# A mixture-of-experts tower: half 1's projections ahead of the last router chunks of half 0, the table matmul inside half 1's router, and low parts redistributed

**Profile.** One profiled execution on the slowest core, in us unless ns is written; L12 is line 12 of the kernel. 1 busy time (PEld: TensorE's weight loads), 2 busy tenths in 40 slices (PEclk: granted clock), 3 DMA queues, 4 the chain that ended last, 5 costly groups with the idle time before them and its releaser, 6 DMA issues.

```text
span 245.8 us, 4442 instructions
## 1 busy us (share of the span) xinstructions
PE 215.2 (88%) x1235; PEld 177.3 (72%) x1237; DVE 132.6 (54%) x309; ACT 108.2 (44%) x197; POOL 98.5 (40%) x108
## 2 busy tenths in 40 slices
PE   8999998699917993599999999999999999999920
PEld 3678556567504871487899999999999999999920
DVE  2665765611788029868965554555455455554400
ACT  4693554736256460316134444343444444444400
POOL 0000988465783029810446444433333444222240
PEclk9999999889975899599999999999999999999985
DMA  6999914990094001000004322212222222211121
GB/s 190 323 338 396 411 52 154 355 362 7 8 334 171 0 0 43 24 21 1 24 21 67 64 31 33 35 31 41 43 43 43 43 43 43 21 21 23 23 22 21
DMA packets 15883, 24.13 MB, mean 98 GB/s; under 512 B 1568, under 2 KB 12064, under 8 KB 15744
## 3 DMA queue, kind: packets, MB, share of 16 engines
q1 hardware_dynamic: 12080, 18.99, 22.3%
q0 software_dynamic: 3648, 4.98, 12.8%
q10 hardware_dynamic: 144, 0.01, 0.0%
HBM read 19.26 MB, written 4.72 MB: 98 GB/s over the span
## 4 chain that ended last, share of the span: by engine, by line
PE 74%; DVE 9%; DMA 5%; ACT 4%; POOL 2%; issue 2%; DVEq 1%; SPq 1%; POOLq 0%
PE bank L967 14%; PE bank L968 13%; PE bank L969 13%; PE bank L1210 6%; PE bank L1057 5%; DMA out_rows<-y_w,scatter_idx 3%; PE bank L1022 3%; DVE lg L707 2%; PE bank L987 2%; PE bank L1093 2%; PE bank L988 2%; PE bank L1072 2%; PE bank L982 2%; PE bank L1094 2%; ACT xn L415 2%
## 5 line engine op out<-in xcount | busy, mean ns | idle before, releaser
L361 POOL DMA_INDIRECT out_rows<-y_w,scatter_idx x19 | 30.3, 1592 | 65.4 <-ACT y_w L517 58.8
L967 PE MATMUL bank<-w2e_hi,hT_hi 128*128 x152 | 44.5, 293 | 0.1
L969 PE MATMUL bank<-w2e_hi,hT_lo 128*128 x152 | 43.0, 283 | 0.0
L968 PE MATMUL bank<-w2e_lo,hT_hi 128*128 x152 | 43.0, 283 | 0.0
L895 DVE TENSOR_TENSOR hpre<-bank,be_bc 128x512 f32<-128x512 f32 x38 | 26.1, 691 | 28.8 <-PE bank L969 27.5
L967 PE MATMUL bank<-w1e_hi,xg_hi 128*128 x76 | 31.2, 411 | 6.2 <-DVE xg_lo L558 6.2
L558 DVE TENSOR_TENSOR hT_lo<-hT_raw,hT_hi 128x512 fp32r<-128x512 f32 x38 | 26.1, 692 | 16.4 <-ACT hT_hi L510 16.4
L330 POOL DMA_INDIRECT xg<-xn_rows,gather_idx x19 | 20.0, 1051 | 28.4 <-DVE scatter_idx L771 15.0
L968 PE MATMUL bank<-w1e_lo,xg_hi 128*128 x76 | 30.4, 399 | 0.0
L969 PE MATMUL bank<-w1e_hi,xg_lo 128*128 x76 | 30.2, 397 | 0.0
L967 PEld LDWEIGHTS bank<-w2e_hi,hT_hi 128*128 128x128 f32 x152 | 29.1, 192 | 0.2 <-issue 0.2
(11 more groups left out here) (180 smaller groups left out, 363.8 us busy)
## 6 DMA issues: line engine op xcount, KB each, us to landing
w1e_raw<-in_we SPq DMA_DIRECT2D x4, 1024.0 KB, 12.1
w2e_raw<-in_we SPq DMA_DIRECT2D x4, 1024.0 KB, 9.2
x_raw<-in_xT SPq DMA_DIRECT2D x12, 256.0 KB, 4.9
be_bc<-in_be SPq DMA_DIRECT2D x1, 2048.0 KB, 7.9
out_rows<-h SPq DMA_DIRECT2D x2, 512.0 KB, 6.8
xn_rows<-xn SPq DMA_DIRECT2D x2, 512.0 KB, 5.8
w_raw<-in_w SPq DMA_DIRECT2D x6, 128.0 KB, 4.6
rw_raw<-in_rw SPq DMA_DIRECT2D x1, 512.0 KB, 6.0
```

Source lines behind the costliest of these rows:

```text
L361: nc.gpsimd.indirect_dma_start(out=out[:, :], out_offset=bass.IndirectOffsetOnAxis(ap=scatter_idx[:, j:j + 1], axis=0), in_=y_w[:, j % 2, ...
L967: T.matmul(dst, st_hi, mv_hi, start=first, stop=False)
L968: T.matmul(dst, st_hi, mv_lo, start=False, stop=False)
L969: return T.matmul(dst, st_lo, mv_hi, start=False, stop=last)
```

**Old kernel.**

| | us |
|---|---|
| time, median of 3 runs (lowest, highest) | 249.23 (248.18, 249.40) |
| the profiled execution's own time | 247.59 |
| its span in the profile | 245.8 |
| TensorE busy | 215.2 (88%) |
| VectorE busy | 132.6 (54%) |
| ScalarE busy | 108.2 (44%) |
| GpSimd busy | 98.5 (40%) |

**Reference program.**

```python
h = silu(patches @ W1 + b1) @ W2 + b2
x = layernorm(h)
h = h + sigmoid(x @ gate_w.T + gate_b) * exclusive_scan(decay, x @ B_w.T @ C_w.T)
x = layernorm(h)
probs = softmax(gelu(x @ rW1 + rb1) @ rW2 + rb2)       # the router, 4 experts
weights, chosen = top_k(probs, 2)
for e in range(4):                                     # tokens not chosen weigh 0
    h = h + (gelu(x @ We1[e] + be1[e]) @ We2[e] + be2[e]) * combine_w[e]
```

**Modification.** On TensorE, projections 4 to 7 and the block sums of half 1 come ahead of `router(2)` and `router(3)`, and the banks are assigned anew; the table matmul stands between `logits(5)` and `router(7)`; there are other counts of warm-up matmuls in other places. On VectorE, `shifts(0)` comes ahead of `embedded(1)`, `residual(3)`, `deviation(1)` and `shifts(1)` ahead of `choose(0)`, and `xg_low(0, 0)` ahead of `choose(1)`; the low parts of expert 1's w2e move to it from GpSimd, which keeps experts 0 and 2. On GpSimd, rw1's low parts come after those of four w1e pieces. On ScalarE the high parts are in another order, and `xg_high(0, 0)` comes ahead of the loading of the Exp table. The diff without the declarations of semaphores:

```diff
@@ -224,11 +225,11 @@
     def bf(ap):
         return ap.bitcast(f32)
 
-    PB = (4, 5, 6, 7, 2, 3, 7, 1)
+    PB = (4, 5, 6, 7, 2, 3, 6, 7)
     SB = (0, 1, 4, 5)
     T1B = ((0, 1), (4, 5))
     T2B = ((0, 1), (2, 3))
-    RB = (6, 7, 1, 6, 6, 7, 1, 4)
+    RB = (6, 7, 1, 2, 6, 7, 1, 4)
     FULL = range(4, 18)
 
     with nc.Block() as block:
@@ -290,33 +291,36 @@
                 ins.then_inc(w1e_ok, 1)
 
             def w2e_low(e, part):
-                pool.wait_ge(w2e_hi_ok, 2 * e + part + 1)
+                pool.wait_ge(w2e_hi_ok if e == 0 else w2e_2_hi_ok, part + 1)
                 for hc in range(4 * part, 4 * part + 4):
                     ins = nc.gpsimd.tensor_tensor(w2e_lo[:, e, hc], w2e_raw[:, e, hc], bf(w2e_hi[:, e, hc]), ALU.subtract)
-                ins.then_inc(w2e_ok, 1)
-
-            pool.wait_ge(cst_in, 32)
-            inverse_deviation(0)
-            pool.wait_ge(rw1_hi_ok, 1)
-            for c in range(DC):
+                ins.then_inc(w2e_pool_ok, 1)
+
+            def rw1_low(c):
+
+                pool.wait_ge(rw1_hi_ok, 1)
                 for q in range(2):
                     s = slice(q * R // 2, (q + 1) * R // 2)
                     ins = nc.gpsimd.tensor_tensor(rw1_lo[:, c, s], rw1_raw[:, c, s], bf(rw1_hi[:, c, s]), ALU.subtract)
-            ins.then_inc(rw1_ok, 1)
+                ins.then_inc(rw1_ok, 1)
+
+            pool.wait_ge(cst_in, 32)
+            inverse_deviation(0)
             w1e_low(0, 0)
             w1e_low(0, 1)
             w1e_low(1, 0)
+            w1e_low(1, 1)
+            rw1_low(0)
             inverse_deviation(1)
-            w1e_low(1, 1)
-            inverse_deviation(2)
+            rw1_low(1)
             w1e_low(2, 0)
             w1e_low(2, 1)
+            inverse_deviation(2)
             w1e_low(3, 0)
             w1e_low(3, 1)
             w2e_low(0, 0)
             w2e_low(0, 1)
             inverse_deviation(3)
-            w2e_low(1, 0)
 
             pool.wait_ge(idx_a_ok, 1)
             pool.wait_ge(xn_stored[0], 16)
@@ -334,7 +338,6 @@
 
             gather(0)
             gather(1)
-            w2e_low(1, 1)
             w2e_low(2, 0)
             gather(2)
             w2e_low(2, 1)
@@ -408,6 +411,12 @@
                 act.wait_ge(gate_in_ok, g + 1)
                 nc.scalar.activation(gate[:, g, :], bank[PB[g]][:, 0:D], ACT.Tanh, scale=0.5).then_inc(gate_ok, 1)
 
+            def w2e_high_2(part):
+
+                s = slice(4 * part, 4 * part + 4)
+                act.wait_ge(w2e_in[2], 16)
+                hi_part(w2e_hi[:, 2, s], w2e_raw[:, 2, s], w2e_2_hi_ok)
+
             def normalise(k):
 
                 act.wait_ge(shift_ok, k + 1)
@@ -446,58 +455,60 @@
             for k in range(2, KC):
                 x_high(1, k)
             hT1_copy(0)
+            w1e_high(0, 0)
+            w1e_high(0, 1)
+            gates(0)
+            gates(1)
+            w1e_high(1, 0)
+            gates(2)
+            w1e_high(1, 1)
+            gates(3)
+            w1e_high(2, 0)
             act.wait_ge(mid_in, 32)
             hi_part(rw1_hi[:, :, :], rw1_raw[:, :, :], rw1_hi_ok)
-            w1e_high(0, 0)
-            gates(0)
-            gates(1)
-            w1e_high(0, 1)
-            gates(2)
-            gates(3)
-            w1e_high(1, 0)
-            w1e_high(1, 1)
             silu(1, 0)
             silu(1, 1)
             table(2, ACT.Gelu)
             normalise(0)
-            w1e_high(2, 0)
+            w1e_high(2, 1)
             xT_high(0)
             hT1_copy(1)
-            w1e_high(2, 1)
             router(0)
+            w1e_high(3, 0)
+            router(1)
+            w1e_high(3, 1)
+            w2e_high(0, 0)
             gates(4)
-            router(1)
-            w1e_high(3, 0)
+            w2e_high(0, 1)
             gates(5)
+            w2e_high(1, 0)
+            gates(6)
+            w2e_high(1, 1)
+            gates(7)
             router(2)
-            w1e_high(3, 1)
+            w2e_high_2(0)
             router(3)
-            gates(6)
-            w2e_high(0, 0)
-            gates(7)
-            w2e_high(0, 1)
-            w2e_high(1, 0)
-            w2e_high(1, 1)
+            w2e_high_2(1)
             normalise(1)
-            w2e_high(2, 0)
+            w2e_high(3, 0)
             xT_high(1)
+            w2e_high(3, 1)
             router(4)
             router(5)
-            w2e_high(2, 1)
             router(6)
             router(7)
-            w2e_high(3, 0)
-            w2e_high(3, 1)
+            for k in range(2):
+                act.wait_ge(h2_stored[k], 16)
+
+            def xg_high(j, par):
+
+                act.wait_ge(xgT_done, j + 1)
+                hi_part(xg_hi[:, par], bank[3][:, 0:D].rearrange("p (c t) -> p c t", c=DC), xg_hi_ok)
+
+            xg_high(0, 0)
             table(3, ACT.Exp)
             act.wait_ge(shifted_ok, 2)
             nc.scalar.activation(ex[:, :, :], lg[:, :, :], ACT.Exp).then_inc(exp_ok, 1)
-            for k in range(2):
-                act.wait_ge(h2_stored[k], 16)
-
-            def xg_high(j, par):
-
-                act.wait_ge(xgT_done, j + 1)
-                hi_part(xg_hi[:, par], bank[3][:, 0:D].rearrange("p (c t) -> p c t", c=DC), xg_hi_ok)
 
             def gelu(j, par, first):
@@ -523,7 +534,6 @@
                 gelu(i - 1, 1 - par, False)
                 weigh(i - 2, par, False)
 
-            xg_high(0, 0)
             table(4, ACT.Gelu)
             xg_high(1, 1)
             xg_high(2, 0)
@@ -663,12 +673,27 @@
             residual(1)
             dve.wait_ge(h2_ok, 2)
             deviation(0)
+            shifts(0)
             embedded(1)
-            shifts(0)
             deviation(1)
             xT_low(0)
             project(4)
             project(5)
+            project(6)
+            residual(2)
+            project(7)
+
+            def w2e_low(e, part, n):
+                s = slice(4 * part, 4 * part + 4)
+                dve.wait_ge(w2e_hi_ok, n)
+                lo_part(w2e_lo[:, e, s], w2e_raw[:, e, s], w2e_hi[:, e, s], w2e_dve_ok)
+
+            w2e_low(1, 0, 3)
+            residual(3)
+            dve.wait_ge(h2_ok, 4)
+            deviation(1)
+            w2e_low(1, 1, 4)
+            shifts(1)
 
             def mark(ins):
                 steps[0] += 1
@@ -862,23 +887,14 @@
                 V.scalar_tensor_tensor(scatter_idx[:, NA:NTP], tab[:, 0, NA:NTP], -1.0, padz[:, NA:NTP], ALU.add,
                                        ALU.add).then_inc(idx_ok, 1)
 
-            project(6)
             choose(0)
             count_up(0, mask_a_ok)
-            residual(2)
-            project(7)
-            residual(3)
-            dve.wait_ge(h2_ok, 4)
-            deviation(1)
             first_positions()
-            shifts(1)
+            xT_low(1)
             first_slots()
-            xT_low(1)
             first_tiles()
-            for part in range(2):
-                s = slice(4 * part, 4 * part + 4)
-                dve.wait_ge(w2e_hi_ok, 2 * (E - 1) + part + 1)
-                lo_part(w2e_lo[:, E - 1, s], w2e_raw[:, E - 1, s], w2e_hi[:, E - 1, s], w2e_last_ok)
+            w2e_low(3, 0, 5)
+            w2e_low(3, 1, 6)
             dve.wait_ge(be_in, 32)
             dve.wait_ge(emap_a_ok, 1)
             dve.wait_ge(xn_stored[1], 16)
@@ -923,9 +939,9 @@
 
 
             e0, e1 = expert_of(0), expert_of(1)
+            xg_low(0, 0)
             choose(1)
             count_up(1, mask_ok)
-            xg_low(0, 0)
             second_weights()
             evacuate(0, 0, True, e0, lambda: xg_low(1, 1))
             second_starts()
@@ -1051,8 +1067,7 @@
                 if g == 2:
                     pe.wait_ge(pt_ok, 1)
                 if g >= 6:
-                    pe.wait_ge(gate_ok, 4)
-                    pe.wait_ge(rh_ok, g - 4)
+                    pe.wait_ge(rh_ok, g - 5)
                 for c in range(DC):
                     ins = T.matmul(bank[PB[g]][:, :], hT1[:, k, c, rows(g % 4)], wcat[:, c, :], start=c == 0,
                                    stop=c == DC - 1)
@@ -1080,11 +1095,9 @@
                 pe.wait_ge(xT_hi_ok, DC * (k + 1))
                 if n == 0:
                     pe.wait_ge(gate_ok, 4)
-                    pe.wait_ge(rw1_ok, 1)
+                    pe.wait_ge(rw1_ok, DC)
                 if n == 3:
-                    pe.wait_ge(rh_ok, 1)
-                if n == 4:
-                    pe.wait_ge(rh_ok, 4)
+                    pe.wait_ge(gate_ok, 5)
                 o = slice(rc * P, (rc + 1) * P)
                 dst = bank[RB[n]][:, :]
                 if n == 2:
@@ -1118,43 +1131,45 @@
             sum_up(1)
             embed(1, 4)
             embed(1, 5)
+            pe.wait_ge(gate_ok, 4)
+            keep_warm(3, 7)
             second_layer(1)
             transpose_xn(0)
             transpose_h(1)
             router(0)
             router(1)
             project(4)
+            project(5)
+            project(6)
+            sum_up(2)
```

(62 more changed lines are left out.)

**Estimate beforehand.** Ahead of the experts, a serial chain between engines was taken to bound the kernel; gains of 8.5, 5.5 and 5 us make 19, less 2 given back: 17 us, so 232 us, range 226 to 240.

**Outcome.** The kernel now needs 6.2% less time.

The changed kernel took 233.66 us (median of 4 runs, 232.13 to 236.05) beside 248.70 us for the kernel before: ratio 0.938, 95% interval 0.931 to 0.946. Timed again, nothing edited, it took 232.56 us beside 248.56: ratio 0.937 (0.933 to 0.940), which is 15.7 us at a time before of 248.6. The medians are over all executions and the ratios over the fast ones, which leave out what is over 1.5% above the fastest of the same kernel (236.05 here), so a ratio does not follow exactly from the two medians.

The account below looks back on a forecast made before the run.

Parts of the forecast that it names:

- The shift ahead of half 1's embedding gives 2 us.: Half 0: shifts(0) no longer behind embedded(1), xn ready when TensorE wants it, router 0 some 2 us earlier.
- With the projections ahead of the router chunks, half 1's xn comes 8.5 us earlier in all.: Project 4 to half 1's xn: about 15 us instead of 21.5; xn near 65.3 instead of 73.80, 8.5 us earlier.
- The lengths that the forecast lists from project 4 to xn: Four projections of 1.75 us, two block sums of 0.9, one router chunk of 1.4, residual to low part 5.5.
- One low part of 1.2 us on this path.: Project 4 to half 1's xn: one low part, counted with residual, statistics and rstd in 5.5 us.
- The table matmul ahead of router 7 gives 5.5 us.: Half 1's xn to indices: 16.6 us becomes about 11 with router 7, logits 6 and warm-up behind the table; 5.5 us.
- the "about 11" us: Time from half 1's xn to the indices expected after the change, against 16.6 us before.
- The first tile's split ahead of half 1's choosing, and half of the low parts gone, give 5 us, of which 2 are lost again between the expert tiles.: Indices to first expert matmul: 10.9 us falls to about 5.5, giving 5 us; choosing moved between expert tiles returns 2.
- The strongest way to the other side: Expert tiles: moved low parts and routing stall each other, all lead lost, 252 us; called unlikely, slower given 0.03.
- the 2 us allowed for it: Between expert tiles: 2 us given back because half 1's choosing, 2.1 us without the stall, moves there on loaded VectorE.

**Why the prediction was right.**

The forecast was 232 us (226 to 240), 17 us less; it measured 233.7 and, timed again, 232.6, about 15.7 us less. Stated outright: the main cause is that TensorE waits far less ahead of half 1's router and ahead of the first expert tile (its idle time in the span fell from 30.6 to 17.6 us), because three serial stretches in front of the expert tiles became shorter. By the trace of the second timing, half 1's normalised rows (xn) start 7.7 us earlier (73.80 to 66.14), the row indices come 4.2 us sooner after them (16.56 to 12.40 us), and from the indices to the second table it takes 3.4 us less (32.17 to 28.73). Together 15.3 of the 15.4 us of the span; behind the second table both kernels take the same 123.1 to 123.3 us. In the slowest execution of the same code, whose span fell by 11.6 us only, the three were 5.9, 2.5 and 3.2 us.

Undone one by one, the parts give a like sum: 2.5 us for the shift, 5.9 for the order of the projections, and 8.6 for the table together with what stands behind it, 17.0 beside 15.7.

- "The shift ahead of half 1's embedding gives 2 us." Right: project 4 starts 2.05 us earlier. With that one call put back alone the kernel took 236.0 us, 2.5 us more by the ratios.
- "With the projections ahead of the router chunks, half 1's xn comes 8.5 us earlier in all." Right: 7.7. The largest part. With that order put back, and two low parts moved that cost nothing measurable alone, the kernel took 238.9 us, 5.9 more. The lengths that the forecast lists from project 4 to xn add up to 15.7 us, which it wrote as "about 15"; 15.9 was measured, after 21.5 before, so the rows had it right to 0.2 us. With the old order back it took 23.6, because its choosing of half 0 now met GpSimd's low parts and its small operations on two tiles took about 0.7 us instead of 0.15 to 0.3.
- "One low part of 1.2 us on this path." Mis-sized in some executions: it took 1.22 us in one execution of the same code and 3.97 in another, and moved the xn from 66.1 to 67.9. Moved out of the path, it brought the xn forward by 0.9 us beside the better of the two and no gain that the times can show (232.3 us). One reason is in the traces: TensorE took up half 1's xn 0.65 us after it came before the change, and 2.5 us after it now, for its own list (the logits, warm-up matmuls and the counts of half 0, which wait for half 0's choosing, now behind half 1's shift on VectorE) became the later of the two. The forecast did not have this limit.
- "The table matmul ahead of router 7 gives 5.5 us." Too much. What the table no longer waits for (router 7, logits 6 and the warm-up matmuls) stood from 85.38 to 89.18 in the trace before, 3.8 us; the "about 11" us that the forecast leaves between xn and the indices do not follow from it. Measured were 4.2 us in one execution and 2.5 in the other, the one with TensorE's clock at the higher level in half 1's first router chunk and the other with it at the lower. Put back alone the table brought the indices 4.8 us later, but 3.3 us to the second table and 2.2 us to the time: between the first expert matmul and the second table it took 21.06 us then instead of 22.85, with 0.5 us of idle TensorE instead of 2.5.
- "The first tile's split ahead of half 1's choosing, and half of the low parts gone, give 5 us, of which 2 are lost again between the expert tiles." The net was right (3 forecast, 3.4 measured), the reason only half right. The step that failed is the claim that the 5.99 us of one subtraction go because of that order and the fewer low parts on GpSimd alone. With both put back the subtraction took 0.69 us and the kernel 233.0 us, as the changed one. Only with the table matmul late as well did it take 6.01 us again, and the kernel 241.6. With the table late but the new order and fewer low parts kept, there was no stall and the kernel took 235.2. So either the new place of the table or the new order with its fewer low parts keeps the choosing from meeting GpSimd's run of low parts at the wrong moment, and the change has both: the three put back together cost 8.6 us, the table alone 2.2, the order alone or with the low parts nothing that can be measured.

By the Trainium skill, SBUF — State Buffer, sections "SBUF: two separate sides" and "Who interferes with whom", a VectorE instruction with two SBUF inputs contends with a GpSimd instruction that reads SBUF, and whoever starts first holds the shared ports for the whole instruction. This case agrees mostly as to which operations are stretched and by how much: tensor-tensor operations on two SBUF tiles took about 0.7 us beside low parts of 0.7 us, and a reduction of one tile between them 0.16 us. It does not agree for the 5.99, 6.01 and 3.97 us, which outlast not one GpSimd instruction but the rest of a run of them; there the measurement decides.

The strongest way to the other side was that moved work would stall the expert tiles until the lead was lost. It did not come about. From the first expert matmul to the second table it took 22.85 us after and 21.27 before, so 1.6 of the 2 us allowed for it were given back there in this profile. TensorE was busy for 20.35 us of that stretch after and 20.36 before, at a granted clock of 0.93 and 0.91, so the 1.6 us are idle time and not the clock; the largest wait is 2.08 us for the second tile's low part, which VectorE writes behind half 1's choosing. In the five other profiles with the same order of VectorE there, the stretch took 21.06 to 23.20 us, so what is given back varies from nothing to 1.9 us.

What stays open: why a VectorE operation on two SBUF tiles sometimes slips in after one GpSimd instruction and sometimes waits for all of them. The starts of 2.7 us into the run that gave 3.97 and 1.22 us differ by under 0.1 us in the records. Whether the old order behind the table is a little faster than the new one (231.4 us beside 232.6, by the ratios 2.5 us, with intervals that just overlap) is open too. The other warm-up matmuls, the new order of ScalarE's high parts and of GpSimd's low parts of rw1 were never put back alone, so what they give is not known.

**What to carry to other kernels.**

Where engines work off fixed lists, price a reorder as a chain of marks (project, normalised rows, indices, table) and add up the lengths of what still stands between two marks; here it gave 17 us where 15.7 came. A long row of a tiny operation (here 5.99 us for one that takes 0.17 alone) points to a collision and not to the cost of that operation: before crediting a part of the change with its end, ask what else moved its moment, since undoing parts one at a time can show little (here 2.2 us and nothing) and 8.6 us for three together. And where small VectorE operations on a serial path can meet a run of GpSimd tensor operations, allow for each of them the length of one of those (0.7 us here), and look at more than one execution: two of the same code differed by 3.8 us here.

**What the runs showed that I had not expected.**

- VectorE's subtraction of 16 columns took 5.99 us before and 6.01 us in the one experiment that brought back its moment (0.48 and 0.49 us ahead of a run of eight GpSimd low parts), and 0.17 to 0.69 us in the others shown.
- One operation of 1024 columns on two SBUF tiles, started 2.7 us into such a run, took 3.97 us in three profiles and 1.22 us in three; GpSimd's run then lasted 5.6 or 6.6 us. Started 4.0 us into the run, it took 2.65 us. Where it was long, it ended 1.1 us after the run. Either engine may be the one that gives way.
- Half 1's rstd on GpSimd, four columns wide, took 1.01 us alone and 1.91 us with a VectorE low part beside it (64.00 to 65.91 in the profile after).
